# A routed attention and feed-forward stage without matmuls of zeros around its loop

### What does this kernel compute?

```python
def step(h, p):
    op = jnp.argmax(h[0, 0, :NOPS])
    q = h @ p['wq'][op]
    k = h @ p['wk'][op]
    v = h @ p['wv'][op]
    attn = jax.nn.softmax(jnp.einsum('bqd,bkd->bqk', q, k) * scale, axis=-1)
    y = jnp.einsum('bqk,bkd->bqd', attn, v) @ p['wo'][op]
    h = jnp.where(p['am'][op], y, h)
    z = jax.nn.relu(h @ p['w1'][op] + p['b1'][op]) @ p['w2'][op] + p['b2'][op]
    h = jnp.where(p['fm'][op], z, h)
    return (h, None)
xs = {...}   # 33 blocks of weights, 19 options each
out, _ = jax.lax.scan(step, x, xs)
```

### What does the change do?

The ten matmuls of zeros in front of the loop, the eleven at the head of each pass and the twelve at its end are left out. The six within attention and all the others in the kernel stay, as does every other instruction.

```diff
-            keep_warm(pe, 10)
-            routed(pe, "pe", attention, ffn, lambda n_act, n_h: keep_warm(pe, 12), lambda row, rank_reg, n: keep_warm(pe, 11))
+            routed(pe, "pe", attention, ffn, lambda n_act, n_h: None, lambda row, rank_reg, n: None)
```

### What does the profiler show before the change?

How to read it: one execution, slowest core, us unless ns; L and a number is a source line. 1 busy time by engine, 2 the same in 40 slices (tenths; PEclk the granted TensorE clock), 3 DMA queues, 4 the chain that set the end, 5 groups by cost and what they waited for, 6 DMA issues and landing times. The chain is left out here.

```text
span 168.3 us, 4022 instructions
## 1 busy us (share of the span) xinstructions
PE 126.8 (75%) x1618; PEld 79.0 (47%) x1624; DVE 96.3 (57%) x346; ACT 37.3 (22%) x106; POOL 48.5 (29%) x68
## 2 busy tenths in 40 slices
PE   6879999899998634666666566666664897968955
PEld 2555886333341314565555455555651432434422
DVE  5587988656733256565555655655559352518332
ACT  3463615462222130000000200000003501106511
POOL 8997900039999522001001600110002000000000
PEclk9969999999999955555555555555555559999999
DMA  4899990000000000000000000000000000000000
GB/s 107 184 212 270 290 229 13 2 0 0 4 0 0 0 0 6 0 4 4 0 6 0 4 0 4 4 0 4 2 4 0 0 22 17 9 26 0 0 0 31
DMA packets 8797, 6.14 MB, mean 36 GB/s; under 512 B 1084, under 2 KB 8524, under 8 KB 8780
## 3 DMA queue, kind: packets, MB, share of 16 engines
q1 hardware_dynamic: 8588, 5.88, 15.2%
q0 software_dynamic: 192, 0.02, 0.4%
HBM read 5.77 MB, written 0.13 MB: 35 GB/s over the span
## 5 line engine op out<-in xcount | busy, mean ns | idle before, releaser
L305 PE MATMUL bank<-zeros 128*128 128x512 bf16 x74 | 22.4, 451 | 2.0 <-POOL zeros L703 1.3
L548 PE MATMUL bank<-a_pw,wsplit 128*128 128x16 bf16 x270 | 12.3, 176 | 13.1 <-DVE a_pw L582 9.5
L548 PE MATMUL bank<-a_ph,wsplit 128*128 128x16 bf16 x270 | 12.3, 177 | 11.3 <-DVE a_ph L582 9.5
L548 PE MATMUL bank<-t_row,wsplit 128*128 128x16 bf16 x360 | 18.5, 174 | 0.0
L548 PEld LDWEIGHTS bank<-a_pw,wsplit 128*128 128x128 bf16 x270 | 9.6, 106 | 16.0 <-DVE a_pw L582 12.1
L548 PEld LDWEIGHTS bank<-a_ph,wsplit 128*128 128x128 bf16 x270 | 9.6, 106 | 14.0 <-DVE a_ph L582 12.0
L548 PE MATMUL bank<-s_row,wsplit 128*128 128x16 bf16 x180 | 14.8, 180 | 0.0
L305 PEld LDWEIGHTS bank<-zeros 128*128 128x128 bf16 x80 | 8.8, 115 | 12.5 <-issue 6.1
L548 PEld LDWEIGHTS bank<-t_row,wsplit 128*128 128x128 bf16 x360 | 14.2, 104 | 0.1
L582 DVE SCALAR_TENSOR_TENSOR a_pw<-bank,negb,rowb 128x16 f32<-128x16 f32 x30 | 7.0, 234 | 10.6 <-PE bank L548 10.6
L582 DVE SCALAR_TENSOR_TENSOR a_ph<-bank,negb,rowb 128x16 f32<-128x16 f32 x30 | 7.0, 234 | 10.6 <-PE bank L548 10.6
(11 more groups left out here) (213 smaller groups left out, 222.4 us busy)
## 6 DMA issues: line engine op xcount, KB each, us to landing
t_e<-in_phi_e SPq DMA_DIRECT2D x1, 1024.0 KB, 9.8
t_o<-in_phi_o SPq DMA_DIRECT2D x1, 1024.0 KB, 13.9
wc<-in_w SPq DMA_DIRECT2D x4, 196.0 KB, 5.2
w53b<-in_w SPq DMA_DIRECT2D x4, 160.0 KB, 6.0
wsw<-in_sw SPq DMA_DIRECT2D x4, 144.0 KB, 4.6
m_raw<-in_mphi SPq DMA_DIRECT2D x1, 512.0 KB, 7.1
cst<-in_const SPq DMA_DIRECT2D x1, 262.0 KB, 3.0
xin<-in_x SPq DMA_DIRECT2D x2, 128.0 KB, 2.2
```

What stands on the lines that cost most here:

```text
L305: pe.matmul(bank[spare][:, :], zeros[:, 0:P], zeros[:, :], start=True, stop=True)
L548: mm = pe.matmul(acc, wsplit[:, s, part, t * P:(t + 1) * P], row[..., 2 - t:2 - t + M4], start=start and t == 0, stop=stop and t == 2)
```

### How long did it take before?

| what | value |
|---|---|
| median of three runs | 172.26 us |
| profiled execution, its span | 170.1 us, 168.3 us |
| TensorE busy, share of the span | 126.8 us, 75% |
| VectorE busy, share of the span | 96.3 us, 57% |
| line 305, matmuls of zeros in the whole kernel | 74 recorded, 22.4 us |
| first code known / weights of the first pass asked for | 135.05 us / 136.05 to 137.3 us |
| zeros ahead of the first pass, spacing of weight loads | 0.43 us from 134 to 138 us, 0.21 us behind it |
| second pass: DMA busy until / first matmul | about 148.5 us / 149.01 us |
| zeros behind the second pass | 163.90 to 166.44 us |
| output: asked for / end of the span | 166.18 us / 168.3 us |

### What was predicted before the run?

The prediction took a serial chain as the bound: code from VectorE, two weight loads by SyncE, then the pass's matmuls. Its terms, -0.3 + 1.3 + 2.1 + 1.2 = +4.3 us, gave 176.5 us, 8 times in 10 between 173.8 and 180.5 us.

### Did it help?

Change in run time: +1.5%.

The changed kernel takes 174.84 us (median of 10 runs, 173.13 to 176.12) against 172.44 us before (10 runs, 170.16 to 173.8). The ratio is 1.0151, with a 95% interval of 1.0083 to 1.0218: slower by about 2.6 us.

What follows compares the result with a forecast made beforehand.

Steps and rivals of the forecast that it cites:

- The main cause: TensorE without the zeros: idles until the weights arrive, granted clock stays at the lower level, real matmuls about twice as long.
- The early start of the first pass: Start of the first pass: its first useful matmul no longer waits behind the zeros, -0.3 us at most.
- The first pass: Feed-forward groups of 0.71 and 0.67 us in the first pass run at the lower clock level, +1.3 us.
- Projections and scores of the second pass: Second pass: projections (1.10 us) and scores (1.11 us) start at the lower clock level too, +2.1 us.
- The delay by the six zeros kept within attention: Attention, second pass: six kept zeros at 0.43 us each instead of 0.21 delay the transposes, an estimated +1.2 us.
- The zeros behind the second pass: End of the second pass: these zeros end at 166.44 us, under the output's transfer, so removal gains nothing.
- The strongest way to no slowdown: Second pass: clock rises within the projections, leaving -0.3 + 1.3 and about half a microsecond, 173.8 us; within 1%: 0.12.

### Why was the prediction right in its main cause and high in its sum?

**The main cause.** The kernel became about 2.6 us slower, as forecast in kind, because its real matmuls lost the clock. Without the zeros TensorE idles while the weights of each pass are fetched, its granted clock stays at 0.50 (1.2 GHz), and the real matmuls that follow run at that level. In three traces of the changed kernel the first pass's two feed-forward groups took 1.30 to 1.31 and 1.11 us, against 0.71 and 0.67 us before, and the second pass's projections and scores (the query, key and score matmuls of attention) 1.96 to 1.97 and 2.02 to 2.06 us, against 1.10 and 1.11 us in the first trace before. That is +1.04 and +1.79 us in the first trace of each kernel. Within one trace of the changed kernel the same feed-forward group took 1.31 us at 0.50 and 0.78 us once the clock was up. With zeros of 16 columns in place of 512, as many and in the same places, the clock stayed at 0.50 and the groups took 1.31, 1.11, 1.97 and 2.15 us: it is the work of the zeros that makes the difference, not their presence in the queue. With full zeros ahead of the passes alone, all four were back at 0.71, 0.67, 1.04 and 1.11 us. With full zeros behind the passes alone the first pass stayed slow (1.31 and 1.12 us), and the second lost the clock again within its projections (1.31 and 2.05 us).

The Trainium skill, page "TensorE: Matmul & The Clock Gate", section "HAM oscillation — how this bites in real kernels", describes a loop that waits for its DMA in each step longer than it computes, so that each step starts at the low clock. By that rule both passes here start at 1.2 GHz; the first trace of the changed kernel agrees, with 0.50 in the stretches from 138 to 142 us and from 146 to 152.7 us, where TensorE did nothing. There the clock had been at 0.50 since the sweeps, so the trace shows it staying low and not a fall in each step.

**The early start of the first pass, forecast as -0.3 us** because the zeros ahead of it ended a little after its weights. The first trace of each kernel has -0.29 us (5.32 us from the first code to the first real matmul instead of 5.61). The kernel before in a second trace has 142.04 - 136.90 = 5.14 us, less than the 5.23 to 5.47 us of the changed kernel's three, so the gain isn't established.

**The first pass, forecast as +1.3 us** from two feed-forward groups that take about twice as long. The two groups cost +1.04 us. Doubling was a little too much: 0.71 became 1.31 us and 0.67 became 1.11 us.

**Projections and scores of the second pass, forecast as +2.1 us** by the same doubling. They cost +1.79 us; 1.10 and 1.11 us became 1.96 and 2.04 us. In a second trace the kernel before had slow scores itself, 2.09 us, so that what it gains from the zeros differs from run to run.

**The delay by the six zeros kept within attention, forecast as +1.2 us.** This step failed. It assumed that the clock would come up only in those zeros, which would then run at the lower level and hold up the transposes behind them. The clock came up before them, at the end of the scores or in the matmuls right behind them, 4.4 to 4.9 us after the first projection, in all three traces of the changed kernel; from the first maximum of the softmax to the output of attention it took 9.04 to 9.05 us, against 9.05 us before. The delay itself can occur: in the trace with zeros of 16 columns the clock rose 8.7 us after the first projection, the kept zeros took 2.56 us, and the same stretch took 10.37 us. Without this term the forecast sum is -0.3 + 1.3 + 2.1 = +3.1 us, and with the measured sizes -0.29 + 1.04 + 1.79 = +2.54 us; the ratio asks for 2.6 us. So the range did not need the failed term: 172.26 + 3.1 = 175.4 us lies in it as well.

**The zeros behind the second pass, forecast as worth nothing.** From the output of attention to the end of the span it took 7.5 us with them and without them, in the first trace of each kernel. In the trace with zeros ahead of the passes alone, the loop, from the first code to the end of the span, took 34.10 us, between the 33.41 and 34.80 us of the kernel before. The zeros behind both passes were out there, and no loss shows in that trace, the fastest of four runs; the median of the four, 173.60 us against 172.78 us, does not settle it.

**The strongest way to no slowdown** was that the clock would rise already within the second pass's projections, for 173.8 us. It did not: the projections stayed slow, at 1.96 to 1.97 us, in every trace of the changed kernel.

**What it was not.** Two differences of the first traces looked like effects and are chance: weights of the second pass that landed 0.90 us later (2.57 and 3.38 us in two traces of the kernel before, 3.47, 2.55 and 3.34 us in three of the changed one), and a first code 2.3 us later (134.89 and 136.90 us before, 137.19, 137.17 and 134.84 us after). The timed ratio alone is weak evidence at this size: the kernel before, timed against itself, gave 1.0114 with an interval of 1.0011 to 1.0218. What carries the verdict is the loop in the traces, 36.03 to 36.81 us against 33.41 to 34.80 us, and without the wait for the second pass's weights 33.22 to 33.48 us against 30.84 and 31.42 us.

### What carries over to other kernels?

Filler matmuls in a wait that has to be sat out anyway can pay, and what they pay is read from the real matmuls behind them: compare the same group's duration at granted clocks of 0.50 and 1.00 before taking them out or putting them in. Place them so that they run until the data arrive, since those ahead of the pass did the work here and those behind it alone did not keep the clock for the second pass (one trace of each). In four traces with zeros of 512 columns TensorE stood still for 0, 1.10, 1.90 and 2.05 us between the last of them and the projections; the clock held in the first two, and fell during or right behind the projections in the other two. When an effect is a couple of microseconds in a kernel whose runs spread over three or more, compare the stage in several traces from an event that the change can't touch, and not totals alone.

### What did the runs show of the hardware that was not expected?

The clock can fall after real matmuls have resumed. In the second trace of the kernel before, TensorE stopped at about 149.45 us, the projections ran from 151.35 us at 1.00, and the clock fell at about 152.8 us, in the short wait behind them; with zeros behind the passes only, it fell at about 151.1 us, in the middle of projections that had begun at 150.42 us after 2 us of idling. A matmul group can so be fast at its head and slow at its tail: those projections took 1.31 us, between the 1.10 and 1.96 us of the two levels.

The rise is just as uneven. After much the same sequence, projections and then scores, it came 4.4 to 4.9 us behind the first projection in the three traces of the changed kernel and 8.7 us behind it in the trace with zeros of 16 columns. What set the moment, no run here shows.
